# A vision-transformer layer with a mixture of experts: rows sent to the experts by scatter instead of looked up by one-hot products

**Trace summary.** One profiled execution on the slowest core, in us unless ns is written; L12 is line 12 of the kernel. 1 busy time (PEld: TensorE's weight loads), 2 busy tenths in 40 slices (PEclk: granted clock), 3 DMA queues, 4 the chain that ended last, 5 costly groups with the idle time before them and its releaser, 6 DMA issues.

```text
span 189.9 us, 3261 instructions
## 1 busy us (share of the span) xinstructions
PE 180.2 (95%) x1192; PEld 162.3 (85%) x1192; DVE 82.7 (44%) x321; ACT 53.3 (28%) x149; POOL 42.4 (22%) x57
## 2 busy tenths in 40 slices
PE   7999999999999999999999999999999999999840
PEld 2777788757779999999999999999999999999710
DVE  0121785587787540154025415215404303117984
ACT  3000014778011210321132032123123123134973
POOL 2000381020002203031222304214223114011830
PEclk9999999999999999999999999999999999999997
DMA  5999622223029629613961792594495396542204
GB/s 195 375 399 369 252 105 104 104 104 104 0 47 428 238 57 408 237 48 93 382 224 48 290 371 79 171 384 178 121 394 217 109 382 235 149 120 82 85 7 124
DMA packets 10921, 37.13 MB, mean 196 GB/s; under 512 B 2028, under 2 KB 5211, under 8 KB 7703
## 3 DMA queue, kind: packets, MB, share of 16 engines
q1 hardware_dynamic: 9491, 34.43, 50.2%
q0 software_dynamic: 1312, 2.42, 4.3%
q10 hardware_dynamic: 100, 0.05, 0.1%
HBM read 32.35 MB, written 4.54 MB: 194 GB/s over the span
## 4 chain that ended last, share of the span: by engine, by line
PE 92%; DVE 4%; issue 1%; ACT 1%; POOLq 0%; POOL 0%; ACTq 0%; DVEq 0%
PE bank L774 37%; PE bank L873 18%; PE bank L596 7%; PE bank L607 4%; PE bank L584 4%; PE bank L749 3%; PE bank L627 3%; PE bank L740 2%; PE bank L888 2%; PE bank L685 2%; PE bank L765 2%; PE bank L637 1%; DVE v_sb L1443 1%; PE bank L757 1%; PE bank L706 1%
## 5 line engine op out<-in xcount | busy, mean ns | idle before, releaser
L774 PE MATMUL bank<-xT,w_sb 128*128 128x208 f32 (+6 forms) x512 | 76.4, 307 | 0.2 <-DVE xT L1346 0.2
L774 PEld LDWEIGHTS bank<-xT,w_sb 128*128 128x128 f32 x512 | 73.8, 190 | 0.5 <-DVE xT L1346 0.5
L1372 DVE TENSOR_TENSOR hid<-gated,bank 128x208 f32<-128x208 f32 (+6 forms) x64 | 21.0, 329 | 76.6 <-ACT gated L1029 76.6
L873 PE MATMUL bank<-hid,w_sb 128*128 128x208 f32 (+5 forms) x224 | 35.0, 314 | 0.0
L1029 ACT ACTIVATE gated<-bank 128x208 f32<-128x208 f32 (+6 forms) x64 | 19.9, 311 | 53.3 <-PE bank L774 53.3
L873 PEld LDWEIGHTS bank<-hid,w_sb 128*128 128x128 f32 x224 | 33.1, 190 | 0.2
L528 POOL DMA_INDIRECT xg<-h_rows,tok_idx x14 | 13.8, 987 | 54.6 <-DVE tok_idx L1260 34.9
L540 POOL DMA_INDIRECT home_rows<-y_sb,home_idx x12 | 11.8, 982 | 37.5 <-issue 30.3
L1010 ACT ACTIVATE yT<-bank 128x416 f32<-128x416 f32 (+5 forms) x7 | 3.2, 462 | 38.6 <-PE bank L873 38.6
L596 PE MATMUL bank<-patch_sb,tok_w_sb 128*128 128x288 f32 x48 | 12.6, 425 | 0.0
L596 PEld LDWEIGHTS bank<-patch_sb,tok_w_sb 128*128 128x128 f32 x48 | 9.8, 204 | 3.1 <-DMA patch_sb<-patches 0.3
(11 more groups left out here) (137 smaller groups left out, 173.4 us busy)
## 6 DMA issues: line engine op xcount, KB each, us to landing
w_sb<-w SPq DMA_DIRECT2D x24, 1024.0 KB, 6.5
patch_sb<-patches SPq DMA_DIRECT2D x6, 288.0 KB, 4.7
home_rows<-y_sb SPq DMA_DIRECT2D x4, 304.0 KB
patch_sb<-home_rows SPq DMA_DIRECT2D x5, 224.0 KB, 4.2
attn_w_sb<-attn_w SPq DMA_DIRECT2D x1, 1024.0 KB, 7.7
tok_w_sb<-tok_w SPq DMA_DIRECT2D x3, 256.0 KB, 3.4
late_rows<-y_sb SPq DMA_DIRECT2D x2, 304.0 KB
late_tok<-late_rows SPq DMA_DIRECT2D x5, 112.0 KB, 2.1
```

The source lines that it names most:

```text
L774: last = pe.matmul(bank[:, m % 4, which * SLOTS:which * SLOTS + width], w13_sb[:, par, which, c0:c0 + 128], x[:, k, 0:width], start=(k == ...
L873: last = pe.matmul(bank[:, 4, m * w:(m + 1) * w], w2_sb[:, par, t, m * 128:(m + 1) * 128], hid[:, t, 0:w], start=(t == 0), stop=(t == MT - 1))
L1372: dve.tensor_tensor(hid[:, m, 0:w], gated[:, m % 2, 0:w], bank[:, m % 4, SLOTS:SLOTS + w], ALU.mult).then_inc(s_hid, 1)
```

**Starting point.**

| | before |
|---|---|
| median of three runs | 192.33 us (192.18 to 192.51) |
| profiled execution, its own time | 191.72 us |
| its span in the profile | 189.9 us |
| TensorE matmul busy | 180.2 us (95%), 1192 instructions |
| VectorE busy | 82.7 us (44%), 321 instructions |
| ScalarE busy | 53.3 us (28%) |
| GpSimd busy | 42.4 us (22%), 57 instructions |
| share of TensorE in the chain that ended last | 92% |
| mean granted clock of TensorE | 0.994 |
| HBM written | 4.54 MB |

**Reference program.**

```python
# x: (16, 3, 96, 96); D = 256; 8 experts, inner width 1024
h = concat(class_token, patchify(x) @ W.T + b) + pos_embedding       # (16, 37, 256)
Q, K = rope(h @ Wq.T + bq), rope(h @ Wk.T + bk)
A = softmax(causal(Q @ K.T / sqrt(256)))
h1 = layernorm(h + (A @ (h @ Wv.T + bv)) @ Wf.T + bf)

logits = h1 @ gate                                                   # (.., 8)
weights, selected = top_k(logits, 2);  weights = softmax(weights)
tok_w = sum over the two choices of weights * one_hot(selected, 8)
eo[e] = (silu(h1 @ w1[e]) * (h1 @ w3[e])) @ w2[e]
out = layernorm(h1 + sum over e of tok_w[e] * eo[e])
```

**Patch.** Every token's `h1` row is written by GpSimd straight to its place in a DRAM tensor with one region of 640 rows per expert, once for its first and once for its second choice. A row carries two more columns, the home rows to which its result is to go, so the second choice needs a second copy of `h1` with other numbers (`h1_x2`, `again`). Row numbers are region base plus place (`row_index`). Rows that no token fills are written before from a blank tile, 5,120 rows of 1,032 bytes from 128 partitions, and carry spare home rows. An expert's rows are then loaded by a plain DMA (`load_x`), and the home indices are copied out of them (`home_index`). The one-hot matrices, `slot_tokens` and `gather` are gone, save one matrix for the last slot; the store of `h1` and one fill of 208 rows are gone; expert 0 still gets its rows from `first_rows`. Padding of the home rows goes from 608 to 640 rows, so that their fills go out from 80 partitions and not 76. The rows of slot 1 are transposed behind the w2 matmuls of slot 0, those of the later slots ahead of them, as before.

```diff
-HOME = (NG - 1) * GT + GROUP_P[-1] + 5
+HOME = 640
 SECOND = 1024.0
 ZERO_ROWS = HOME // 2
 ZERO_P = ZERO_ROWS // (2 * ST)
-ZERO_DMAS = 7
+ZERO_DMAS = 6
 TANH_IN = 3
-HOME_ORDER = (1, 0) + tuple(range(2, E - 1))
+HOME_COL, LATE_COL, XW = D, D + 1, D + 2
+REGION = 640
+DUMP = 2 * 128
+X_ROWS = E * REGION
...
     for g in range(NG):
-        token = g * GT + np.arange(128)
-        c[:, C_TID + 2 * g] = token // 4 * 4
-        c[:, C_TID + 2 * g + 1] = token % 4 + SLOTS
+        token = DUMP + g * GT + np.arange(128)
+        for k in range(2):
+            c[:, C_TAG + 4 * g + 2 * k] = token + k * HOME
+            c[:, C_TAG + 4 * g + 2 * k + 1] = token
+            c[:, C_DUMP + k * NG + g] = X_ROWS + k * NG + g
+    c[:, C_BASE:C_BASE + E] = np.arange(E) * REGION - 1
...
-    h1_dram = nc.dram_tensor("h1_rows", (SLOTS + TOK, D), F32, kind="Internal").ap()
-
-    y_home = nc.dram_tensor("home_rows", (SLOTS + 2 * HOME, D), F32, kind="Internal").ap()
-    y_late = nc.dram_tensor("late_rows", (SLOTS + HOME, D), F32, kind="Internal").ap()
-    homes = y_home[SLOTS:SLOTS + 2 * HOME, :].rearrange("(k t) d -> t k d", k=2)
+    x_dram = nc.dram_tensor("x_rows", (X_ROWS + 2 * NG, XW), F32, kind="Internal").ap()
+    x_parts = x_dram[0:X_ROWS, :].rearrange("(e r) c -> e r c", e=E)
+
+    y_home = nc.dram_tensor("home_rows", (DUMP + 2 * HOME, D), F32, kind="Internal").ap()
+    y_late = nc.dram_tensor("late_rows", (DUMP + HOME, D), F32, kind="Internal").ap()
+    homes = y_home[DUMP:DUMP + 2 * HOME, :].rearrange("(k t) d -> t k d", k=2)
...
+        blank = sb("blank", [128, 2, XW])
...
+        h1_x = sb("h1_x", [GROUP_P[0], NG, XW])
+        h1 = h1_x[0:GT, :, 0:D]
+        h1_x2 = patch_sb[0:GROUP_P[0]].rearrange("p h k t -> p (h k t)")[:, 0:NG * XW].rearrange("p (g c) -> p g c", c=XW)
...
-            sp.wait_ge(s_setup, 3)
-            sp.dma_start(h1_dram[0:SLOTS, :].rearrange("(p r) d -> p r d", r=ST), y_sb[:, 0]).then_inc(s_zeros, 16)
+            sp.wait_ge(s_blank, 2)
+            sp.dma_start(x_dram[0:X_ROWS, :].rearrange("(r p t) c -> p r (t c)", p=128, t=2),
+                         blank[:].rearrange("p t c -> p (t c)").unsqueeze(1).broadcast_to([128, X_ROWS // DUMP, 2 * XW])).then_inc(s_x_blank, 16)
+            sp.wait_ge(s_setup, 4)
             for rows, n in ((y_home, 4), (y_late, 2)):
                 for r in range(n):
-                    sp.dma_start(rows[SLOTS + r * ZERO_ROWS:SLOTS + (r + 1) * ZERO_ROWS, :].rearrange("(p r) d -> p r d", r=2 * ST),
+                    sp.dma_start(rows[DUMP + r * ZERO_ROWS:DUMP + (r + 1) * ZERO_ROWS, :].rearrange("(p r) d -> p r d", r=2 * ST),
                                  y_sb[0:ZERO_P].rearrange("p a t d -> p (a t) d")).then_inc(s_zeros, 16)
-
-            for g in range(NG):
-                finished(sp, g, s_h1, s_h1_late)
-                for p0, p1 in parts(g):
-                    sp.dma_start(h1_dram[SLOTS + g * GT + p0:SLOTS + g * GT + p1, :], h1[p0:p1, g, :]).then_inc(s_h1_dram, 16)
 
             sp.wait_ge(s_order, 1)
 
             def expert_at(p):
                 return sp.value_load(order[0:1, p:p + 1], min_val=0, max_val=E - 1)
+
+            def load_x(p, e):
+
+                h, w = HALF_W[p], WIDTH[p]
+                sp.dma_start(xg[0:h, p % 3], x_parts[bass.ds(e, 1), 0:w, :].rearrange("o (t p) c -> p (o t) c", p=h)).then_inc(s_xg[p], 16)
 
             e1 = expert_at(1)
             load_w13(e1, 1)
             load_w2(e1, 1)
+            sp.wait_ge(s_x_rows, 16 * 2 * NG)
+            load_x(1, e1)
+            load_x(0, 0)
             for p in range(E):
                 par = p % 2
                 if p + 2 < E:
                     e = expert_at(p + 2)
                     sp.wait_ge(s_gu_mm, MT * p + MT)
                     load_w13(e, par)
+                    if p > 0:
+                        sp.wait_ge(s_y_dram[(p - 1) % 2], 16 * ST * ((p + 1) // 2))
+                    load_x(p + 2, e)
                     sp.wait_ge(s_y_mm, p + 1)
                     load_w2(e, par)
...
+            pool.memset(blank[:, :, 0:D], 0.0).then_inc(s_blank, 1)
+            pool.memset(h1_x[:, :, 0:D], 0.0).then_inc(s_setup, 1)
...
-            def gather(p):
-
-                par, h = p % 2, HALF_W[p]
-                pool.wait_ge(s_idx, p)
-                pool.sem_inc(s_gathers, 1)
-                for t in range(ST):
-                    pool.indirect_dma_start(xg[0:h, par, t, :], None, h1_dram[:, :],
-                                            bass.IndirectOffsetOnAxis(tok_idx[0:h, par, t, :], 0)).then_inc(s_xg[par], 16)
+            def again(g):
+
+                n = GROUP[g]
+                finished(pool, g, s_h1, s_h1_late)
+                pool.tensor_copy(h1_x2[0:n, g, 0:D], h1[0:n, g, :]).then_inc(s_h1_x2, 1)
+
+            def dispatch(b):
+
+                pool.wait_ge(s_row_idx, b + 1)
+                for g in range(*BATCHES[b]):
+                    n = GROUP_P[0] if GROUP[g] == GT else GROUP[g]
+                    for k, rows in enumerate((h1_x, h1_x2)):
+                        pool.indirect_dma_start(x_dram[:, :], bass.IndirectOffsetOnAxis(row_idx[0:n, k, g:g + 1], 0),
+                                                rows[0:n, g, :], None).then_inc(s_x_rows, 16)
 
             def scatter(p):
 
                 par, h = p % 2, HALF_W[p]
                 rows = y_late if p == LATE else y_home
-                pool.wait_ge(s_home, HOME_ORDER.index(p) + 1)
+                pool.wait_ge(s_home, p + 1)
                 pool.wait_ge(s_yr, p + 1)
                 if 0 < p < LATE:
                     pool.wait_ge(s_y_dram[1 - par], 16 * ST * ((p + 1) // 2))
@@ -540,13 +560,16 @@
                     pool.indirect_dma_start(rows[:, :], bass.IndirectOffsetOnAxis(home_idx[0:h, p, t, :], 0),
                                             y_sb[0:h, par, t, :], None).then_inc(s_y_dram[par], 16)
 
-            pool.wait_ge(s_h1_dram, 16 * 2 * NG)
+            for g in range(NG):
+                again(g)
+            pool.wait_ge(s_tags, 2)
+            pool.wait_ge(s_h1_x2, NG)
+            pool.wait_ge(s_x_blank, 16)
+            for b in range(2):
+                dispatch(b)
             pool.wait_ge(s_zeros, 16 * ZERO_DMAS)
-            gather(1)
-            for p in range(2, E):
-                gather(p)
-                scatter(p - 2)
-            scatter(LAST - 1)
+            for p in range(LAST):
+                scatter(p)
...
-            def slot_tokens(buf, h, tid):
-
-                for t in range(ST):
-                    for g in range(NG):
-                        n = GROUP[g]
-                        last = pe.matmul(bank[0:h, 7, 3 * t:3 * t + 3], sel[0:n, buf, g, t * h:(t + 1) * h],
-                                         tid[0:n, g, :], start=(g == 0), stop=(g == NG - 1))
-                return last
-
-            def rows_transposed(par, h):
+            def rows_transposed(buf, h):
 
                 for k in range(DT):
                     for t in range(ST):
                         last = pe.transpose(bank[:, 5, (k * ST + t) * h:(k * ST + t + 1) * h],
-                                            xg[0:h, par, t, k * 128:(k + 1) * 128], cst[0:h, C_ID:C_ID + h])
+                                            xg[0:h, buf, t, k * 128:(k + 1) * 128], cst[0:h, C_ID:C_ID + h])
                 return last
 
...
-                    if m == 1 and p == 0:
-
-                        pe.wait_ge(s_sel, 1)
-                        slot_tokens(1, HALF_W[1], tid_b[:, 1]).then_inc(s_idx_mm, 1)
-                    if m == 4 and p == 0:
-
-                        pe.wait_ge(s_sel, 2)
-                        pe.wait_ge(s_home, 1)
-                        slot_tokens(0, HALF_W[0], tid_b[:, 0]).then_inc(s_idx_mm, 1)
+
+            def next_rows(p):
+
+                pe.wait_ge(s_xg[p], 16)
+                rows_transposed(p % 3, HALF_W[p]).then_inc(s_xT_mm, 1)
 
             for p in range(LAST):
                 par, w = p % 2, WIDTH[p]
                 gates(p)
 
-                pe.wait_ge(s_xg[1 - par], 16 * ST * (p // 2 + 1))
-                rows_transposed(1 - par, HALF_W[p + 1]).then_inc(s_xT_mm, 1)
-                if p + 2 < E:
-                    pe.wait_ge(s_sel, p + 3)
-                    pe.wait_ge(s_home, p + 2)
-                    slot_tokens((p + 2) % 3, HALF_W[p + 2], tid_b[:, p + 2]).then_inc(s_idx_mm, 1)
-
-
+                if p > 0:
+                    next_rows(p + 1)
                 pe.wait_ge(s_w2[par], 16 * (p // 2 + 1))
                 for m in range(DT):
                     for t in range(MT):
...
-            dve.tensor_copy(tid_b[:, :, :, 0:2], cst[0:GT, C_TID:C_TID + 2 * NG].rearrange("p (g c) -> p g c", c=2).unsqueeze(1).broadcast_to([GT, E, NG, 2]))
+            dve.tensor_copy(blank[:, :, HOME_COL:XW], spare.unsqueeze(2).broadcast_to([128, 2, 2])).then_inc(s_blank, 1)
+            dve.tensor_copy(h1_x[:, :, HOME_COL:XW], tags[:, 0]).then_inc(s_tags, 1)
```

(148 more changed lines are left out.)

19 lines of the change are left out of this document (removed).

**After the run.** The edit cost 0.96% of the run time.

The changed kernel takes 194.36 us (median of four runs, 193.88 to 194.84) beside 192.25 us before: a ratio of 1.0096 with a 95% interval of 1.0056 to 1.0136. It is 2 us slower, where 189.7 was forecast. The profiled execution took 193.88 us, with a span of 192.0.

What follows compares the result with a forecast made beforehand. TensorE was taken to set the pace in the expert stage, 180.2 us busy of 189.9. Terms: -7.1 + 0.6 + 0.6 + 2.0 = -3.9, with 1.3 kept back, giving 189.7 us, range 187.2 to 192.6.

Steps and rivals of the forecast that it cites:

- What the products are worth: TensorE, expert stage: the 96 small matmuls turning one-hot selections into slot numbers go, -7.1 us.
- the copy of the second expert's rows to SBUF: Behind the first expert's w2 matmuls: rows are transposed there, so their copy lies open, +0.6 us.
- Routing: Ahead of the experts, on VectorE: row numbers of both batches and the tag copy add together about +0.6 us.
- The blank fill: Long before the scatters: it goes out while the DMA engines are little used and costs nothing.
- The wait for the rows: Before the second expert: rows there at 74.8, wanted at 73.3; stall about +1.5 us, put at 2 for GpSimd's h1 copies.
- the 1.3 us kept back for slower issues: Scatters on GpSimd: 1.3 us of the gain held back because chained issues may be slower than the two seen.
- The clock: TensorE's pause before the second expert: clock falls only in the slow-scatter case, x 6 us later; not in the sum.
- The other side: Scatters beside second expert's weights issue or land at 1.8 us apiece, x 6 us later, clock falls: 195 us; slower 0.14.

Runs made afterwards that it cites:

- both edits: Changed kernel with the tag copy moved ahead of the first places and the last group's scatters given 48 partitions instead of 37: 186.87 us, ratio 0.9695 to the kernel before.

**Why the forecast was wrong.**

The changed kernel takes 194.36 us for 192.25 before, where 189.7 was forecast. The main cause of the measured outcome is the late arrival of the second expert's rows: TensorE stands idle for 5.16 us after the first expert, and because it stands idle its clock is halved, which costs about 3.2 us more. The forecast had the wait at 1.5 us (2 in its sum) and the clock at nothing. With that wait removed (scatters started earlier, and the last two given 48 partitions) the kernel took 186.87 us, 3% less than before the change.

**What the products are worth: right.** The forecast took 7.1 us off for the 96 small matmuls and gave 0.6 back for the copy of the second expert's rows to SBUF, which now lies open, 6.5 net. In the kernel with the wait removed, from the first matmul of slot 0 (the first expert) to that of slot 1 it is 18.56 us for 20.6 before, and from there to the end of the last w2 matmuls 99.1 for 103.3: 6.2 us.

**Routing: too dear by 0.6.** The new steps on VectorE that make the row numbers were to delay the start of the first expert by about 0.6 us. In the trace the tokens' places come at 51.17 for 51.20 before and slot 0 starts at 54.81 for 54.9. The steps of the first batch fitted into a gap of 0.66 us in which VectorE had waited for TensorE. Those of the second took the place of two steps of 0.17 and 0.21 us, which the change moves into slot 0 and of which the forecast does not speak, and of a wait of 0.37 us behind them.

**The blank fill: right.** Its 5.3 MB landed 30.6 us after their issue at 10.1, so by 40.7, 14 us before the first scatter. HBM written went from 4.54 to 10.34 MB without a cost that the trace shows.

**The wait for the rows: the step that failed, 5.2 us for 1.5.** The chain to the rows was seen as it is: twelve scatters in a row, all behind a tag copy of 0.17 us that stands 3.3 us after the first row numbers, then a plain load. The issues came 1.25 us apart (the last one 1.66) for 1.29 forecast, so the 1.3 us kept back for slower issues were not needed. Three terms were mis-sized, all the same way. The last scatter was given 2.6 us to land, the median of scatters of 78 to 104 rows; it took 4.9. The load of the rows was given the 2.1 us of another load and took 2.94. And TensorE was ready at 71.96, not at 73.3, because routing cost nothing and the slot runs in 17.15 us for 17.8 forecast. That makes 2.3, 0.8 and 1.3 us more; 0.8 us less for an earlier last issue and shorter hops between queues brings 1.5 to 5.1, which is the wait measured but for rounding. A last scatter of the changed kernel is not like the scatters of before: it has 37 rows. With 48 rows instead it landed in 2.23 us, and the kernel took 190.06 us. The trace agrees in part. From 72 to 74 us, with the last scatter alone in flight, the DMA engines' busy share is 0.04 and 0.02, less than one engine of 16; in the us before, with two in flight, it is 0.23, which is more than two engines. So the number of rows is shown as the cause of the slow landing, and the number of engines is not.

**The clock: named as a risk, and not in the sum.** This is the second step that failed. The forecast put a fall of the clock only beside rows that come 6 us later, and nothing for it beside its own wait. It fell after 5.16 us of waiting, after 2.4 (tag copy earlier alone, 190.61 us) and after 1.9 (48 partitions alone), and stayed low for about 10, 7 and 3.5 us. With matmuls of a zero tile in the wait, and the wait as long, the kernel took 190.60 us: the first 16 matmuls of slot 1 went from 5.85 to 3.08 us. The Trainium skill, "TensorE: Matmul & The Clock Gate", Part 1, says that TensorE gets half of its 2.4 GHz after it was idle. By that rule the wait should carry a second price in slot 1, and the trace agrees, with 5.85 us for 3.08.

**The books.** Taken off: 6.2 us of products net of the open copy, and 0.1 of an earlier start. Added: 5.16 us of wait, 5.85 - 3.08 = 2.77 of slow matmuls and 0.97 - 0.51 = 0.46 of slow transposes, 8.4 in all. That leaves +2.1 us, and the spans differ by 2.1. No disputed part is left over.

**The other side was named with the wrong size.** It was said that scatters of longer rows might issue or land slowly and the clock fall in the pause, 195 us in all, at a chance of 0.14. That is what happened in kind; but the issue was as fast as forecast (1.25 us apart for 1.29), and the landing of the last scatter was slow for the number of rows, not their length.

**What to carry to other kernels.**

When work is taken out ahead of a wait, the consumer comes sooner and the wait grows by the same time; size the chain of the last producer by its own shape, not by a median of others. Before twelve transfers in a row, look at what the first one waits for and at the shape of the last one: a tag copy of 0.17 us in the wrong place cost some 4 us, and so did 37 rows where 48 would have done, each with its part of the clock in it. A pause of TensorE of about 2 us should be booked with its second price, the half clock behind it, here 1.8 us behind 1.9 us of waiting, 2.8 behind 2.4 and 3.2 behind 5.16. If the pause can't be closed, it can be filled: matmuls of a zero tile gave back 4.0 us here by the median times, and 3.4 by the traces.

**What the runs showed of the hardware.**

- The last scatter, of 37 rows of 1,032 bytes, landed 4.7 to 4.9 us after its issue (the one before it 4.2 to 4.3) and took 1.35 us to issue; with 48 rows it landed after 2.2 us (3.7 in the kernel with both edits) and took 0.89 to issue.
- Scatters of 112 such rows landed after 2.6 to 2.8 us where they went out ahead of the weights of slot 1 (the first two with the tag copy earlier, alone and with the padding), and after up to 7.4 us beside those weights.
- The granted clock fell to half after waits of 5.16, 2.4 and 1.9 us, and not after the 0.75 us for the copy of the rows alone. With 1.9 us it fell only when TensorE was at work again, so a short wait is paid for behind it. The shorter the wait, the shorter the low stretch: 3.5 us, 7 and 10, from one profiled execution each.
- In the profiled execution with both edits the clock was also low from 46 to 50 us, in the routing, which the others did not show; slot 0 began 1.5 us later there. The other executions of that kernel show the same spread: two with a mean granted clock of 0.985 took 186.40 and 186.52 us, two with 0.975 and 0.976 took 187.59 and 187.22. So single spans of these kernels differ by about a us or more before the place of the change is reached.
